# Stage ends of a seven-stage decoder kernel: one barrier instead of two, no drain of GpSimd, semaphores cleared in the next stage

### Which function is being tuned?

```python
# layer 0
x1 = layernorm(x  + latent_attention(x))            # 16 heads, causal, latent size 64
x2 = layernorm(x1 + strided_cross_attention(x1, ctx))  # 8 heads, head h reads rows h, h+8, ...
x3 = layernorm(x2 + shared_expert(x2) + sum over the 6 chosen of 64 experts)
# layer 1
x4 = layernorm(x3 + linear_attention(x3))           # 16 heads
x5 = cross_attention(x4, ctx)                       # 16 heads, position bias, gate, layernorm
y  = layernorm(x5 + bit_ffn(x5))                    # quantised activations, weights in {-1, 0, 1}
```

### What does the change do?

Blocks end without GpSimd's drain, and `Store.end` no longer emits instructions: it puts the semaphores on a list. The next stage's GpSimd clears what is on the list near its beginning, behind its first memsets where it has some. The last stage's are cleared behind its block, ahead of one barrier of all engines.

```diff
@@ class Store @@
+    spent = []
...
     def end(self):
-        self.nc.clear_and_free_semaphores(self.semaphores)
-        self.nc.all_engine_barrier()
+        Store.spent = Store.spent + self.semaphores
+
+    @classmethod
+    def clear_spent(cls, nc):
+
+        nc.clear_and_free_semaphores(cls.spent)
+        cls.spent = []
...
@@ in each of the seven stages @@
-        with nc.Block() as block:
+        with nc.Block(no_gpsimd_drain=True) as block:
@@ strided cross-attention, GpSimd's list (linear, cross-attention and feed-forward alike) @@
                 nc.gpsimd.memset(prob[:], 0.0).then_inc(const_ready, 1)
                 pool.wait_ge(power_set, 1)
+                Store.clear_spent(nc)
                 pool.wait_ge(w_in, W_ALL)
@@ decoder @@
     bit_ffn(nc, NB, x5, out, ffn_w)
+    Store.clear_spent(nc)
+    nc.all_engine_barrier()
```

### What did one profiled run look like?

One profiled execution on the slowest core, in us unless ns is written; L12 is line 12 of the kernel. 1 busy time (PEld: TensorE's weight loads), 2 busy tenths in 40 slices (PEclk: granted clock), 3 DMA queues, 4 the chain that ended last, 5 costly groups with the idle time before them and its releaser, 6 DMA issues. The chain is left out here.

```text
span 2180.0 us, 60448 instructions
## 1 busy us (share of the span) xinstructions
PE 1913.7 (88%) x21298; PEld 1446.5 (66%) x21298; DVE 1430.0 (66%) x3458; ACT 991.3 (45%) x1977; POOL 1000.9 (46%) x1042
## 2 busy tenths in 40 slices
PE   7999979997998499759999689999999999984665
PEld 4677758886888277548888456666676767652332
DVE  3777756775877444336766457777676767655998
ACT  2555534441111043323444245555555555534897
POOL 1333331221777443355553136565656565642443
PEclk8999989997999599968999689999999999985556
DMA  5311118992211399443331111110101010001111
GB/s 181 107 36 34 34 52 289 331 330 80 54 54 49 114 299 296 127 133 100 96 97 39 46 31 31 32 35 28 37 25 37 25 37 25 21 9 31 58 57 42
DMA packets 157099, 192.81 MB, mean 88 GB/s; under 512 B 27971, under 2 KB 140614, under 8 KB 157013
## 3 DMA queue, kind: packets, MB, share of 16 engines
q1 hardware_dynamic: 146741, 189.07, 27.7%
q0 software_dynamic: 10272, 2.62, 0.6%
HBM read 140.78 MB, written 77.51 MB: 100 GB/s over the span
## 5 line engine op out<-in xcount | busy, mean ns | idle before, releaser
L2964 DVE TENSOR_REDUCE xa_kq<-xa_A 100x4 f32<-100x1444 f32 x128 | 212.7, 1661 | 158.1 <-PE xa_A L2633 158.1
L2792 ACT ACTIVATE xa_prob<-xa_A 121x1600 f32<-121x1600 f32 x96 | 144.5, 1505 | 235.3 <-PE xa_A L2660 235.3
L2867 POOL TENSOR_TENSOR xa_prob<-xa_prob,xa_exp_bias 121x1600 f32<-121x1600 f32 x64 | 228.5, 3571 | 40.8 <-ACT xa_prob L2792 40.8
L1429 POOL DMA_INDIRECT slot_rows<-rt_x_again,rt_slot_u x150 | 154.7, 1031 | 67.5 <-issue 62.7
L2892 POOL TENSOR_TENSOR xa_o_rstd<-xa_o_var,xa_power 100x1 f32<-100x1 f32 x32 | 17.8, 555 | 241.4 <-DVE xa_o_var L3004 241.4
L2660 PEld LDWEIGHTS xa_A<-xa_q2T,xa_kqT 17*121 17x121 f32 x3072 | 92.3, 184 | 46.0 <-issue 29.0
L2633 PE MATMUL xa_A<-xa_kqT 16*100 16x361 f32 x1024 | 113.0, 511 | 6.8 <-ACT xa_prob L2792 6.8
L1675 POOL DMA_INDIRECT contrib<-ex_y,ex_place_u x64 | 62.2, 973 | 120.4 <-ACT ex_y L1727 107.9
L2660 PE MATMUL xa_A<-xa_q2T,xa_kqT 17*121 17x100 f32 x3072 | 108.5, 278 | 4.8 <-DVE xa_kq L2964 4.2
L2577 PE MATMUL xa_C<-xa_wk,xa_rows_T 128*121 128x256 f32 x384 | 103.8, 409 | 1.7 <-ACT xa_rows_T L2772 1.7
L2577 PE MATMUL xa_C<-xa_wv,xa_rows_T 128*121 128x256 f32 x384 | 101.3, 401 | 0.0
(11 more groups left out here) (352 smaller groups left out, 5150.8 us busy)
## 6 DMA issues: line engine op xcount, KB each, us to landing
ex_w<-in_w13T SPq DMA_DIRECT2D x64, 352.0 KB
contrib<-xs_zero SPq DMA_DIRECT2D x30, 640.0 KB
la_rows<-contrib SPq DMA_DIRECT2D x16, 1200.0 KB
xs_ctxT<-in_ctxT SPq DMA_DIRECT2D x32, 512.0 KB
xa_rows_t<-in_ctx SPq DMA_DIRECT2D x96, 121.0 KB
ex_w<-in_w2T SPq DMA_DIRECT2D x64, 176.0 KB
slot_rows<-xs_zero SPq DMA_DIRECT2D x32, 272.0 KB
ex_x_t<-slot_rows SPq DMA_DIRECT2D x64, 136.0 KB, 5.7
```

The lines of the kernel that those rows point to most:

```text
L1429: nc.gpsimd.indirect_dma_start(slot_rows, bass.IndirectOffsetOnAxis(slot_u[:, k, n:n + 1], 0), x_again[:, k, :], None, bounds_check=SLOTS ...
L2792: nc.scalar.activation(prob[:, n, :].rearrange("p (h a) -> p h a", h=HPG), A[:ROWS, :, 0:G * T], ACT.Exp, scale=EXP_SCALE).then_inc(exp_re ...
L2867: nc.gpsimd.tensor_tensor(chunk, chunk, exp_bias[:, n, :].unsqueeze(1).to_broadcast([ROWS, HEADS, T]), ALU.mult).then_inc(biased, 1)
L2964: nc.vector.tensor_reduce(kq[:T, k, NCH, 4 * j:4 * j + 4, DH:DH + 1].rearrange("p h o -> p (h o)"), A[:T, :, 0:src_len], axis=AXIS_X, op=A ...
```

### How fast was the old version?

| | before |
|---|---|
| median of 3 runs | 2173.53 us |
| lowest, highest | 2172.13, 2187.19 us |
| profiled execution, its own time | 2181.74 us |
| its span | 2180.0 us |
| TensorE busy | 1913.7 us (88%) |
| VectorE busy | 1430.0 us (66%) |
| GpSimd busy | 1000.9 us (46%) |
| ScalarE busy | 991.3 us (45%) |

### What did the forecast say?

The last engine at each stage end was taken to set the time there. Two drains (8.8 us) plus barriers and clears at six ends (4.8 us) gave 13.6 us less: 2161 us, range 2153 to 2171 us.

### What happened to the run time?

The edit saved 1.1% of the run time.

The changed kernel took 2151.93 us (median of 6, 2146.75 to 2159.26) against 2175.03 us of the kernel before (median of 6 in the same comparison): ratio 0.989, 95% interval 0.986 to 0.992, so 16 to 30 us are gone.

The account below looks back on a forecast made before the run.

Parts of the forecast that it names:

- its sum of 13.6 us: At the stage ends: 8.8 us for two drains plus 4.8 us for barriers and clears, 0.6% of the time.
- GpSimd's two drains behind its indirect DMAs: Ends of routing and experts: drains of 3.5 and 5.3 us come last before the barrier; both go, 8.8 us.
- the 4.8 us forecast: Second barrier with the clearing ahead of it, about 0.8 us, goes at six ends: 4.8 us.
- a drain which ends before SyncE's last wait is free: Five of seven ends, set by SyncE's wait for the last store: taking GpSimd's drain away gives nothing.
- the drains behind the indirect DMAs can go: Routing and experts wait for these DMAs by semaphore anyway, so the drain protects nothing; 8.8 us go.
- the drain's time can come back: Behind GpSimd's indirect DMAs: if a wait shows elsewhere without the drain, only some 5 us are left; no separate chance.
- The rival that the clears hold up GpSimd's first product: Six stage starts: 1.4 us lost against 0.8 gained, drains' time returning in loads; about 2177 us; no separate chance.
- The rival that idle time costs clock in proportion: Follow-up forecast, idle time between stages: TensorE's clock costs 10 us per 13, so about 120 us more; no chance given.

### Why was the prediction right in its parts and short in its sum?

The prediction was 2161 us, with 2153 to 2171 us as the range; the changed kernel took 2151.9 us, just below it. (From 2173.5 us its sum of 13.6 us gives 2160 us.)

**The main cause: dead time between the stages is gone, some 14 us of it.** The measured gain was 23 us in one comparison (16 to 30) and 18 us in another (12 to 24). Of this GpSimd's two drains behind its indirect DMAs are the largest part: taken away alone they gave 8.3 us (5.2 to 11.5), and they had stood last ahead of the barrier with 3.5 and 5.3 us. The second barrier with the clears ahead of it gave 0.7 to 0.8 us at each of five ends and 1.05 us at the sixth, by the first load or matmul behind each block, about 4.7 us against the 4.8 us forecast.

**That a drain which ends before SyncE's last wait is free was right.** Taken away at those five ends alone, the drains gave nothing (ratio 1.0014, 0.9997 to 1.003).

**That the drains behind the indirect DMAs can go, since the stages wait for these DMAs by semaphore anyway, was right for this kernel.** With the two drains gone and all else as before, the next drain of GpSimd lasted at most 139 ns. The Trainium skill, *DMA: Bandwidth & Descriptors*, section "Two DMAs through the same engine are not ordered", gives the completion semaphore as the ordering a kernel has: once the full increment has arrived, the data has landed. In the changed kernel the next stages' loads began 0.6 us behind the barrier, which shows that nothing held them; no run here shows when the scattered rows had landed. But the drain's time can come back: with a fill of a tile and a barrier of all engines put in right behind the experts' block, the drain behind the fill lasted 6.5 us where the others lasted 1.2 us, the same 5.3 us. In the changed kernel, where GpSimd makes seven short fills behind that block and then drains ahead of its clears, it does not come back; its drains there lasted 49 to 122 ns:

```profile
L103 POOLq DRAIN  x3: 49/49/122, 916.8 to 917.1; - x3
```

What GpSimd does in those 5.3 us, and why it is due in the one case and not in the other, was not settled.

**The rival that the clears hold up GpSimd's first product fell.** In all six later stages that product (or the first indirect DMA) came 0.2 to 1.1 us sooner behind the block's barrier than before.

**The step that failed: the sum stopped at the ends.** The prediction took 13.6 us for all, as if everything inside the stages stayed as it was. Drains and starts did give about that (8.8 + 4.7 us by the rows), but the last stage is some 2.7 us shorter than its earlier start explains. It lasted 187.0 to 187.3 us in the three profiles with the clears inside the stage and nothing put in ahead of it, against 190.5 to 191.5 us in the three that have all ends' clears ahead of the stages, as before: 3.7 us less, and the start is 1.05 us of that.

The cause is TensorE's granted clock. With the earlier start it alternates between 2.4 and 1.2 GHz from tile to tile for nine of the 25 tiles, where 22 matmuls take 2.65 or 4.85 us, and is at 2.4 GHz for part of each tile ahead of these; with the later start it stays at 1.2 GHz through most of the stage. There TensorE did 4.7 to 5.0 us of matmuls in each 6.8 us. With the clears and the barrier put back ahead of the last stage alone, on one chip with the whole change, the stage was 191.5 us long again, 2.6 us of that behind a start 1.7 us later. The whole kernel was 5.6 us slower in the medians (the intervals overlap), and the mean clock of all twelve runs (0.893 to 0.904) fell below that of all six of the whole change (0.909 to 0.918). So moving the start changes the pattern of the clock, which is shown.

Why a shift of 1 to 2 us does it is not. It is neither the place of the clears nor the distance from the barrier by itself. With some 12 us of idle time put in ahead of the same stage, its clears inside it and its first matmul 5.8 us behind the last barrier as in the changed kernel, the stage took 189.6 us at a clock of 0.55. What goes with the pattern in all eight profiles is how long TensorE had been idle ahead of the stage's first matmul: 12.1 to 12.2 us in the three with 187 us, 13.0 us or more in the five with 189.6 to 191.5 us. Nothing was run to test that.

The Trainium skill, *TensorE: Matmul & The Clock Gate*, section "What's actually happening", has two levels of the clock set by recent activity, which the stretches at 1.00 and 0.50 agree with. It also says that the monitor runs freely, not reset by a kernel's start, and that the outcome varies from run to run; by that rule the pattern would be a lottery. Here it mostly was not: with the late clears, with all drains kept or none, the mean clock was 0.906 or more in all 20 runs. But the kernel before reached 0.907 or more in 7 of the 39 runs beside the experiments (2 of 22 on one chip, 5 of 17 on the other), so the later start does not always lose it.

**Cross-attention is likely a second such case.** It lasted 749.3 to 753.0 us in four profiles with the early start, 755.6 to 756.0 us in three without, at a clock of 0.96 against 0.95. Its start explains 0.7 us; on the average some 3 us are left (1.9 us at the least), with TensorE's busy time lower by 1.7 to 6.3 us. With idle time put in ahead of it, it took 754.7 us at 0.95. No run isolated it. With both, the account is 8.8 + 4.7 + 2.7 + 3 = 19 us, inside both measured intervals.

**The rival that idle time costs clock in proportion fell.** With 79.6 us of idle time put in between the stages the kernel took about 86 us more (an estimated 79 to 94 us), not 120 us.

**The rest is not placed.** Some 4 us of the 23 us of the first comparison have no account, and may be chance: the interval reaches down to 16 us. The first stage, ahead of any end, took between 313.6 and 320.2 us in eight profiles, and linear attention 300.9 to 312.4 us; single profiles cannot place 3 us in such a stage, and the range of 18 us around the prediction did not allow for it.

### What carries over to other kernels?

Look at each end of a stage for what comes last ahead of the barrier: only that wait is worth taking away. Here a drain behind indirect DMAs was 3.5 to 5.3 us of it, while one that ended before a store's wait was worth nothing. Then ask what the stages behind will do: where TensorE's clock changes its level within a stage, as in this last one, a start 1 to 2 us earlier or later can change the clock for most of the stage. Such a term has to be in the range even when no instruction inside the stage changes.

### What did the runs show of the hardware that was not expected?

- For nine tiles TensorE's clock fell into a rhythm with the tiles, one at 2.4 GHz and one at 1.2 GHz. The same rhythm came back in three profiles of kernels with the same start of the stage (stage lengths 187.0, 187.2 and 187.3 us), and not in the one with idle time ahead of that start (189.6 us).
- A stage in which TensorE was busy for 118.8 us instead of 105.3 us, with the same work at a lower clock, took only 2.6 us more behind its first matmul: VectorE set its pace, busy for 164 us in both.
- GpSimd's drain behind indirect DMAs whose completion had already been waited for took 3.5 and 5.3 us at the block's end. It took at most 139 ns at the clears right behind the block when that one was gone, and at most 122 ns behind seven short fills; but behind a fill of 1.2 us in a barrier the 3.5 and 5.3 us were back.
